# One block in place of two in a fused latent-attention kernel: the barrier between preparation and attention gives way to single semaphore waits

## The edit

Both parts are put into one `nc.Block()`, so that no engine waits for all others between them. The semaphores of `prepare` live as long as the kernel. Each engine gets, in its first steps of attention, waits for single producers: TensorE waits for the copies of `base_ps` (two of four tiles for the first half of the scores, all for the second); ScalarE for the low parts of the rotary queries ahead of the first exponentials and for the stored values ahead of the first query copies; VectorE for the stored keys and values ahead of the first low query parts; GpSimd for the last base product ahead of its clearing of `rot_l01` and for the last linear product ahead of its first gather; SyncE for the copies of `y` ahead of the last store of `linear`.

```diff
+        self.keys_out, self.values_out = sem("keys_out"), sem("values_out")
+        self.based, self.linear_done, self.y_done, self.r_low = sem("based"), sem("linear_done"), sem("y_done"), sem("r_low")
...
-def prepare(nc, keep, x, ...):
+def prepare(nc, block, whole, keep, x, ...):
...
         def sem(name):
-            return ctx.enter_context(nc.semaphore(name))
+            return whole.enter_context(nc.semaphore("first_" + name))
...
-        block = ctx.enter_context(nc.Block())
...
-def attend_and_combine(nc, keep, top, ...):
+def attend_and_combine(nc, block, keep, top, ...):
...
-        block = ctx.enter_context(nc.Block())
...
             sp.wait_ge(y_out, 16 * (GROUPS - 1))
+            sp.wait_ge(y_done, TILES)
             sp.dma_start(linear[(GROUPS - 1) * GROUP:GROUPS * GROUP, :, :].rearrange("a p n -> p a n"),
...
         def _(pool):
+            pool.wait_ge(based, GROUPS)
             clear_low(pool, nc, rot_l0[1], zeroed)
...
                     if first:
                         pool.wait_ge(turned_stored, 32)
+                        pool.wait_ge(linear_done, TILES)
...
                 since(pe, exp_done, 2 * t - 1)
+                if prev is None:
+                    pe.wait_ge(y_done, TILES - 2)
                 scores(0, par, keys_of, kind)
...
                 since(pe, exp_done, 2 * t)
+                if prev is None:
+                    pe.wait_ge(y_done, TILES)
                 scores(1, par, keys_of, kind)
...
+                    if prev is None:
+                        act.wait_ge(first_turned, 2)
                     nc.scalar.activation(prob[half][:, 0:width], score_ps[:, half, 0:width], ACT.Exp,
...
+                if prev is None:
+                    act.wait_ge(all_values_out, 16 * GROUPS)
                 if unit.has_next:
                     latent_high(n + 1, 1 - par, 0)
...
                 if kind == CORNER:
+                    if prev is None:
+                        dve.wait_ge(all_keys_out, 16 * KEY_STORES * GROUPS)
+                        dve.wait_ge(all_values_out, 16 * GROUPS)
                     if unit.has_next:
                         latent_low(n + 1, 1 - par, 0)
...
     with ExitStack() as ctx:
         with ExitStack() as first_phases:
             keep = Persistent(nc, first_phases)
-            last_rows = prepare(nc, keep, x, ...)
+            block = ctx.enter_context(nc.Block())
+            last_rows = prepare(nc, block, ctx, keep, x, ...)
             top = Top(nc, ctx)
-            attend_and_combine(nc, keep, top, keys, values, turned, ...)
+            attend_and_combine(nc, block, keep, top, keys, values, turned, ...)
```

More of the change, by code:

```diff
@@ L128, in __init__ @@
         self.turned_stored, self.y_out = sem("turned_stored"), sem("y_out")
+        self.keys_out, self.values_out = sem("keys_out"), sem("values_out")
+        self.based, self.linear_done, self.y_done, self.r_low = sem("based"), sem("linear_done"), sem("y_done"), sem("r_low")
 Y_STORES = GROUPS
+KEY_STORES = 9
 SPREADS = 4
@@ L176, in __init__, with prepare @@
         (self.total,), (self.rows,) = homes(nc, ctx, "right", HQ, ((("total0", HQ, F32),), (("rows0", HQ, F32),)))
-def prepare(nc, keep, x, w_all, w_uq, w_uk, w_qr, lora_b, cos, sin, keys, values, linear, turned_out):
+def prepare(nc, block, whole, keep, x, w_all, w_uq, w_uk, w_qr, lora_b, cos, sin, keys, values, linear, turned_out):
     ctx = ExitStack()
@@ L265, in prepare @@
         work_used = sem("work_used")
-        based = sem("based")
+        based, linear_done, y_done = keep.based, keep.linear_done, keep.y_done
         router_x = sem("router_x")
@@ L271, in prepare @@
         weighted_done = sem("weighted_done")
-        linear_done = sem("linear_done")
-        y_done = sem("y_done")
         rope_s = sem("rope_s")
@@ L278, in prepare @@
         r_added = sem("r_added")
-        r_high, r_low = sem("r_high"), sem("r_low")
-        keys_out, values_out = sem("keys_out"), sem("values_out")
+        r_high, r_low = sem("r_high"), keep.r_low
+        keys_out, values_out = keep.keys_out, keep.values_out
         keys_in, values_in = keep.keys_in, keep.values_in
@@ L291, in prepare @@
         ROPE = 5
-        KEY_STORES = 9
         COUNTED = 8
-        block = ctx.enter_context(nc.Block())
         @block.sync
@@ L927, with attend_and_combine @@
 EARLY = UNITS - 2
-def attend_and_combine(nc, keep, top, keys, values, turned, w_uv, w_o, heads_out, sums_out, inverses, x, linear, last_rows, out):
+def attend_and_combine(nc, block, keep, top, keys, values, turned, w_uv, w_o, heads_out, sums_out, inverses, x, linear, last_rows, out):
     ctx = ExitStack()
@@ L978, in attend_and_combine @@
         turned_stored, y_out = keep.turned_stored, keep.y_out
+        all_keys_out, all_values_out = keep.keys_out, keep.values_out
+        based, linear_done, y_done, first_turned = keep.based, keep.linear_done, keep.y_done, keep.r_low
         q_scored, q_high, q_split = keep.q_scored, keep.q_high, keep.q_split
@@ L1768, in program @@
             keep = Persistent(nc, first_phases)
-            last_rows = prepare(nc, keep, x, w_all, w_uq, w_uk, w_qr, lora_b, cos, sin, keys, values, linear, turned)
+            block = ctx.enter_context(nc.Block())
+            last_rows = prepare(nc, block, ctx, keep, x, w_all, w_uq, w_uk, w_qr, lora_b, cos, sin, keys, values, linear, turned)
             top = Top(nc, ctx)
-            attend_and_combine(nc, keep, top, keys, values, turned, w_uv, w_o, heads_rows, sums, inverses, x, linear, last_rows, out)
+            attend_and_combine(nc, block, keep, top, keys, values, turned, w_uv, w_o, heads_rows, sums, inverses, x, linear, last_rows, out)
 def layout(L0_attn_x, L0_attn_W_DQ, L0_attn_W_UQ, L0_attn_W_QR, L0_attn_W_DKV, L0_attn_W_UK, L0_attn_W_UV,
```

## The program it belongs to

```python
xn = _layernorm(x, axis=-1)
c_Q = x @ W_DQ.T                       # in attention x is xn
q_C = (c_Q @ W_UQ.T)...                # 16 heads of 128
q_R = rope((c_Q @ W_QR.T)..., pos)     # 16 heads of 64
c_KV = x @ W_DKV.T
k_C = (c_KV @ W_UK.T)...; k_R = rope(x @ W_KR.T, pos); v = (c_KV @ W_UV.T)...
scores = jnp.clip(einsum('bhqd,bhkd->bhqk', q, k), -80.0, 80.0)
weights = softmax(where(causal, scores, -inf) / sqrt(192))
s = einsum('bhqk,bhkd->bhqd', weights, v)... @ W_O.T
g = _silu(xn @ weight.T + routed_lora(xn))
return x + s * g
```

## The kernel as it stood

| what | value |
|---|---|
| measured time, three runs | 1397.4 us median (1396.15 to 1398.92) |
| profiled execution | 1396.97 us, span 1395.4 us |
| busy TensorE / VectorE / ScalarE / GpSimd | 98% / 82% / 56% / 9% of the span |
| chain that ended last | PE 75%, DVE 7%, ACT 3%, issue 3%, DMA 1% |
| granted TensorE clock, mean | 0.997 of full |
| last group of `prepare`: the four copies `y<-base_ps` | 144.14 to 146.72 us |
| first matmul of the attention | 148.08 us |

### Its profile

The page is one execution under the profiler, slowest core; times in us unless marked ns, Lnnn a source line. Parts: engine busy times, 40 slices in busy tenths (PEclk is TensorE's granted clock), DMA queues, the critical chain, the costliest instruction groups (busy, mean ns, idle before and its releaser), DMA issues.

```text
span 1395.4 us, 27675 instructions
## 1 busy us (share of the span) xinstructions
PE 1368.5 (98%) x9810; PEld 1158.9 (83%) x9810; DVE 1144.1 (82%) x1339; ACT 781.8 (56%) x861; POOL 128.0 (9%) x179
## 2 busy tenths in 40 slices
PE   7999889999999999999999999999999999999998
PEld 6888668788888888888888889888899699978887
DVE  7666578899889898989989898898789888957664
ACT  5233566676666666666666666666666656533221
POOL 0001121110110101010010100111100011022121
PEclk9999999999999999999999999999999999999999
DMA  8333675534434424242242422444412233165552
GB/s 302 117 99 121 194 212 173 162 108 148 127 98 144 123 88 120 86 129 89 64 132 79 121 86 64 124 156 144 130 57 64 68 110 117 44 208 176 173 164 90
DMA packets 110337, 174.91 MB, mean 125 GB/s; under 512 B 9560, under 2 KB 65112, under 8 KB 107736
## 3 DMA queue, kind: packets, MB, share of 16 engines
q1 hardware_dynamic: 93832, 108.99, 24.7%
q0 software_dynamic: 16464, 65.37, 16.2%
HBM read 125.83 MB, written 48.50 MB: 125 GB/s over the span
## 4 chain that ended last, share of the span: by engine, by line
PE 75%; DVE 7%; ACT 3%; issue 3%; DMA 1%; POOL 0%; ACTq 0%; DVEq 0%; POOLq 0%
PE score_ps L1327 29%; PE out_ps L1349 20%; PE score_ps L1445 4%; PE score_ps L1446 4%; PE score_ps L1447 4%; DVE prob_l L1639 2%; ACT prob_h L1505 2%; PE out_ps L1368 1%; PE out_ps L1369 1%; PE out_ps L1372 1%; DVE prod L1598 1%; PE score_ps L1297 1%; ACT prob L1499 1%; DVE prob L1626 1%; PE score_ps L1300 1%
## 5 line engine op out<-in xcount | busy, mean ns | idle before, releaser
L1505 ACT CAST prob_h<-prob 128x1024 fp32r<-128x1024 f32 (+1 forms) x288 | 289.5, 1005 | 237.4 <-DVE prob L1621 189.6
L1639 DVE TENSOR_TENSOR prob_l<-prob,prob_h 128x1024 fp32r<-128x1024 f32 (+1 forms) x288 | 335.9, 1166 | 41.0 <-ACT prob_h L1505 39.6
L1327 PE MATMUL score_ps<-q_h,key_slot 64*128 64x512 f32 x1792 | 366.5, 389 | 0.0
L1499 ACT ACTIVATE prob<-score_ps 128x1024 f32<-128x1024 f32 (+1 forms) x288 | 282.0, 979 | 135.4 <-PE score_ps L1327 91.9
L1349 PE MATMUL out_ps<-prob_h,value_slot 64*128 64x512 f32 (+1 forms) x1792 | 353.7, 377 | 1.3
L1634 DVE TENSOR_TENSOR total<-total,prob 128x1024 f32<-128x1024 f32 (+1 forms) x256 | 294.8, 1151 | 0.0
L1349 PEld LDWEIGHTS out_ps<-prob_h,value_slot 64*128 64x128 f32 x1792 | 183.0, 184 | 33.2 <-DVE prob_l L1639 7.5
L1621 DVE TENSOR_SCALAR prob<-prob 128x1024 f32<-128x1024 f32 x224 | 155.0, 692 | 65.9 <-ACT prob L1499 65.8
L1327 PEld LDWEIGHTS score_ps<-q_h,key_slot 64*128 64x128 f32 x1792 | 183.2, 184 | 24.9 <-issue 5.1
L1327 PE MATMUL score_ps<-q_l,key_slot 64*128 64x512 f32 x896 | 182.7, 387 | 0.0
L1327 PE MATMUL score_ps<-rot_hh,key_slot 64*128 64x512 f32 x896 | 182.5, 387 | 0.0
(11 more groups left out here) (228 smaller groups left out, 2015.2 us busy)
## 6 DMA issues: line engine op xcount, KB each, us to landing
key_slot<-keys SPq DMA_DIRECT2D x144, 256.0 KB, 2.7
value_slot<-values SPq DMA_DIRECT2D x144, 128.0 KB, 2.3
rot_hh<-turned POOLq DMA_DIRECT2D x32, 512.0 KB, 6.3
heads_rows<-head_rows POOLq DMA_DIRECT2D x15, 1024.0 KB, 9.6
turned<-rot_hl POOLq DMA_DIRECT2D x14, 1024.0 KB, 5.2
rows<-heads_rows SPq DMA_DIRECT2D x28, 512.0 KB, 5.6
rot_l<-turned POOLq DMA_DIRECT2D x32, 256.0 KB, 7.5
linear<-y SPq DMA_DIRECT2D x4, 1024.0 KB, 4.2
```

What stands on the lines that cost most here:

```text
L1327: mm = pe.matmul(score_ps[:, half, c * 512:(c + 1) * 512], keys_of[ROWS[r], :], moving[par][ROWS[r], half * HW + c * 512:half * HW + (c + ...
L1499: nc.scalar.activation(prob[half][:, 0:width], score_ps[:, half, 0:width], ACT.Exp, scale=QK_SCALE).then_inc(exp_done, 1)
L1505: nc.scalar.copy(prob_h[half][:, 0:width], prob[half][:, 0:width]).then_inc(high_done, 1)
L1639: nc.vector.tensor_tensor(p_l, p, p_h, ALU.subtract).then_inc(split, 1)
```

## Timing with the edit

Run time stayed within half a per cent, down by 0.17%.

The kernel after takes 1395.19 us (median of 22 runs), the kernel before 1397.26 us (22 runs); the ratio is 0.9983 with a 95% interval of 0.9977 to 0.9989, that is 2.4 us less (1.5 to 3.2). Two of the 22 runs of the kernel after were slow ones (1507.29 and 3503.64 us), and the ratio leaves them out.

The account below looks back on a forecast made before the run. The prediction took TensorE, 98% busy, to bound the kernel. A lead of 3.2 us, 2.1 of pause and 1.1 of clock, came off 1397.4 us to give 1394.2 us, range 1392.2 to 1396.2.

Parts of the forecast that it names:

- the pause of TensorE: Step from preparation to attention: without the barrier's 1.98 us of idle time, TensorE starts its first scores 2.1 us earlier.
- the clock that falls behind the pause: First scores, 149.5 to 152.7 us: granted clock 0.50 was expected to become full clock without the pause, worth 1.1 us.
- the data were ready and the first scores follow at once: Start of attention: second copy of y ends near 145.4 us, so scores follow 0.23 us after the last product.
- 3.2 us at the first exponential: First half of the scores: ten matmuls end near 148.4 us instead of 151.59, so the first exponential starts 3.2 us earlier.
- the lead is kept to the end: After the first exponential: one chain through ScalarE and VectorE holds TensorE's next steps, so the lead stays 3.2 us.
- the gather for unit 1: Before unit 1: it lands near 160.5 us, unit 1 would start at 162.0, leaving about 1.5 us of slack.
- the gather for unit 2: Among the later gathers, said to hang on steps that move with the chain; no separate size was given.
- that the 3.2 us hold in every execution: Whole kernel: the 3.2 us lead was subtracted in full from 1397.4 us, giving 1394.2 us.
- The way to a slower time: Pauses behind units 0 and 1: four clock falls at 1.5 us and a delayed gather, about 1400.2 us; slower 0.04.

## Review

### Why the prediction was right in its direction and range and too large in its size

**The main cause.** The barrier made TensorE start the attention 1.9 to 2.6 us after its last product, and it starts 0.24 us after it now; with TensorE alone made to wait 2.2 us, and every other engine left with its single waits, the kernel took as long as the one with the barrier (ratio 1.0001, interval 0.9992 to 1.0010), and with TensorE late by the same time but busy as well (1.0004, 0.9995 to 1.0013). The measured gain is 2.4 us (ratio 0.9983, 0.9977 to 0.9989), in a second measurement 2.9 us (0.9979, 0.9970 to 0.9988). So TensorE's late start is enough to explain it. In the traces of the two kernels with TensorE held back, 2.1 and 2.0 us of the delay against the kernel after are there at the first exponential, and the rest comes at a wait for a later gather (told below). A part of up to about 1 us from the start of another engine, the code of the second block or the loads would lie within these intervals and is not excluded.

**What was forecast.** 1394.2 us: 2.1 us for the pause of TensorE, and 1.1 us because the clock that falls behind the pause would not fall, all kept to the end. Measured 1395.19.

**Right: the data were ready and the first scores follow at once.** They start 0.24 us after the last product in both traces of the kernel after (147.76 behind 147.52, 147.99 behind 147.75).

**Right: in the trace that was read, 3.2 us at the first exponential.** The prediction added 2.1 us of pause and 1.1 us of clock. From the last product to the first exponential it was 5.88 us before and is 2.71 us after.

**Right: the lead is kept to the end.** From the first to the eighth exponential every trace of every variant takes 34.9 us, so ScalarE, VectorE and TensorE pass a lead or a delay on as it is. From the first exponential to the end, the six traces with a fall of 3.4 us near 190 us take 1243.6 to 1243.9 us, with the barrier and without.

**Right, with less room than was worked out: the gather for unit 1 is in time.** It landed at 163.0 us and was needed at 163.84, 0.8 us of slack and not 1.5. In the trace of the kernel before, its last part is issued at 151.74 us and lands at 160.8, where the prediction had 160.5, so the forecast slack was 1.2. In that of the kernel after, the last part took 9.36 us from issue to landing instead of 9.07 and was issued 0.1 us later behind the last product.

**Missed: the gather for unit 2.** The prediction let the later gathers move with the chain. TensorE waits for this one in every trace and goes on 37.1 and 37.3 us after the first exponential in the two traces of the kernel after, 37.6 to 37.9 in the four with the barrier, and 37.3 to 38.1 in the four with one block and a late TensorE. The store of rotary queries ahead of this gather is issued 21.2 us after the first exponential in all ten and takes 5.7 and 5.9 us to land in the kernel after, 6.3 to 6.5 with the barrier, 6.4 to 6.9 in the others. That is where the first two traces lie 0.8 us further apart than at the first exponential. No run asks why, and whether it belongs to the change or to a few executions stays open.

**Wrong: that the 3.2 us hold in every execution.** The size was read from one trace, and the transition has two forms. All ten traces, in us; the falls are the stretches at a granted clock of 0.50. "Pause part filled" is the kernel before with three matmuls without a use behind the last product. The four rows "late" and "long pause" are the kernel after with TensorE alone held back ahead of its first scores, idle behind one or five more copies of ScalarE, or busy with 9 or 25 matmuls without a use:

| kernel | last product | first scores after it | first exponential after it | fall behind it | fall near 190 us | last product to end |
|---|---|---|---|---|---|---|
| before | 145.71 | 2.37 | 5.88 | 3.4 | 3.4 | 1249.7 |
| before, 2nd | 145.53 | 2.58 | 5.96 | 3.4 | 3.4 | 1249.7 |
| before, 3rd | 147.46 | 1.87 | 4.45 | none | 3.4 | 1248.0 |
| barrier kept, pause part filled | 147.46 | 1.63 | 4.22 | none | 3.4 | 1248.0 |
| after | 147.52 | 0.24 | 2.71 | none | none | 1245.8 |
| after, 2nd | 147.75 | 0.24 | 2.71 | none | 3.4 | 1246.6 |
| TensorE late, idle | 147.39 | 2.23 | 4.82 | none | 6.8 | 1249.6 |
| TensorE late, filled | 146.85 | 2.28 | 4.74 | none | 6.8 | 1250.2 |
| long pause, idle | 147.42 | 6.54 | 10.90 | 6.8 | 6.8 | 1255.8 |
| long pause, filled | 148.10 | 5.91 | 8.37 | none | 3.4 | 1252.2 |

The two traces of the kernel before with an early last product have the long pause and the fall; the third has neither. Against it the change is worth 4.45 less 2.71, 1.7 us at the first exponential. So the two terms of the forecast, 2.1 us of pause and 1.1 us of clock, measured 1.6 us (1.87 less 0.24) and 0.1 us in that execution, where the clock did not fall. With gains of 3.2 and 1.7 us by the kind of execution, a mean of 2.4 us is what about as many of each kind would give; that share is an estimate, and it supposes that an early execution of the kernel after also reaches its first exponential after 2.7 us, which no trace shows.

**Why the pause is longer when the preparation is early.** Two things hold the barrier: ScalarE's last copy of y, and SyncE, which waits there for the key stores of the last group. SyncE's wait and the row ahead of it, in the first trace of the kernel before, then the same in the third:

```profile
144.19 0.39 SPq L348 DMA_DIRECT2D turned<-xn  x1
...
144.14 2.58 ACT L614 COPY y<-base_ps 128x512 f32<-128x512 f32 x4 [1.83 <-PE base_ps L508]
...
SPq L182 <- DMA keys<-key_out: 2.7, 1, 2.7
```

```profile
145.94 0.40 SPq L348 DMA_DIRECT2D turned<-xn  x1
...
145.89 2.58 ACT L614 COPY y<-base_ps 128x512 f32<-128x512 f32 x4 [1.83 <-PE base_ps L508]
...
SPq L182 <- DMA keys<-key_out: 2.2, 1, 2.2
```

In the first SyncE is through at about 144.6 + 2.7 = 147.3 us, 0.6 us behind ScalarE's 146.7; in the third at about 146.3 + 2.2 = 148.5, together with ScalarE's 148.5. In both TensorE starts 0.8 us after that. The second trace, early too, has 144.4 + 2.9 = 147.3 us. So an early preparation waited for the landing of its stores and then lost more to the clock. The three spans of the kernel before are 1395.4, 1395.3 and 1395.5 us, though their last products lie up to 1.9 us apart: the transition ate what the preparation had won, and the first exponentials are only 0.4 us apart (151.59, 151.49, 151.91). This is read from the order in three traces; no run took the store out of the barrier. The prediction did not ask which engine came last to the barrier.

**Why the preparation is early or late.** The late one does not need the change: the third trace of the kernel before has it. It is the moment at which TensorE reaches its full clock at the start of the kernel. From 14.5 to 18.0 us, in the first trace of the kernel before, in its third, and in the kernel after:

```profile
14.50:18.00 3.50, 3.43 (x27) 3.22 (x28) 1.77 (x5) 1.51 (x4) 0.00 (x0) 1.00 0.99 403
```

```profile
14.50:18.00 3.50, 3.50 (x17) 3.50 (x18) 1.32 (x4) 0.76 (x2) 0.00 (x0) 1.00 0.99 399
```

```profile
14.50:18.00 3.50, 3.50 (x17) 3.50 (x18) 1.33 (x4) 0.76 (x2) 0.00 (x0) 1.00 0.99 373
```

The same work, but 27 matmuls in the first and 17 in the others. Matmuls of 264 columns start 0.12 us apart in the first and 0.22 in the others. Matmuls of 512 columns start 0.23 us apart at a granted clock of 1.00 and 0.43 at 0.50, which for 264 columns is 0.12 and 0.22; so the first runs at 2.4 GHz there and the others at 1.2. That is the 1.8 us. All stood still for about 1.5 us just ahead of it, waiting for the normalised rows. The Trainium skill, "TensorE: Matmul & The Clock Gate", section "Part 1: The HAM clock gate (the "warmup" mystery)", says that the number of slow matmuls at the start differs from run to run for one and the same kernel; the three traces of the kernel before agree.

**The way to a slower time** that was named, more falls behind the later pauses, did not come, and the gather for unit 1 stayed in time: the mean granted clock of the kernel after is 0.9992 over 20 executions and 0.9986 over 11, of the kernel before 0.9976 over 33. The wait for the gather of unit 2 has a fall of 3.4 us in six traces, of 6.8 in three and none in one, and from the first exponential to the end they take 1243.6 to 1243.9, 1244.8 to 1245.5 and 1243.1 us. These differences hold the length of that wait as well as the clock, and no run parts the two. All three with 6.8 us are kernels with TensorE held back; their wait is the longest too, 3.3 to 3.4 us.

**What stays open.** How often the kernel before has the long pause, and whether its length or something else made the clock fall: pauses of 1.98 and 2.20 us did, one of 1.84 did not. No trace of the kernel after, or of its variants, shows an early preparation: none of six, against two of four with the barrier, too few to tell whether the change makes it rarer. Whether the kernel after then ends up to 1.9 us earlier was not seen in a trace; its two shortest executions (spans of 1391.4 and 1391.8 us, against 1393.3 and 1394.4 in its traces) would fit.

### What to carry to other kernels

Before you price a barrier by one trace, find the engine that came last to it, and ask what that engine waits for: here it was a store's landing in one execution and the landing and a copy together in another, and at the first exponential the barrier's price was 3.2 us or 1.7 us accordingly. When the trace at hand holds a stretch at half clock behind a pause, take its cost as the upper end of a range and not as a term of the sum, until a second trace of the same kernel shows it again with the same beginning. And read the lead from the last common instruction of the two kernels, not from the span's start: the start hid 1.8 us that arose in a part which the change does not touch.

### What the hardware showed that was not expected

- A pause of TensorE of 1.98 or 2.20 us was followed by 3.4 us at 1.2 GHz in two traces; pauses of 1.84, 1.48 and 0.55 us there were not, and behind later pauses of 1.79 and 1.45 us the clock stayed at full as well. A pause of 6.15 us was followed by the half clock from the first matmul on: the granted clock was 0.50 from 151.0 us, the first scores came at 153.96.
- In the two traces with a fall behind the barrier the clock fell only 1.3 and 1.5 us after the scores had started (149.39 behind 148.08, 149.60 behind 148.11), so the first matmuls behind the pause ran at full speed (0.23 us apart) and the later ones at half (0.43 us apart).
- At the start of the kernel the column of the granted clock reads 1.00 while the matmuls lie as far apart as at 1.2 GHz (0.22 us for 264 columns against 0.12 us). There the distance of the matmuls tells the clock, and the column does not.
